# A retention layer with a ternary feed-forward part on one core: loads moved in the line, one product moved to a later slot, one step of the tail moved on VectorE

## The chip, the cores and the metric

One core of a Trainium2 chip runs the whole program. The metric is the device time of one execution in microseconds (us). PE is the matrix engine (TensorE), PEld its weight loads, DVE is VectorE, ACT is ScalarE, POOL is GpSimd, SP is SyncE. SP and ACT issue the DMAs, each on a queue of its own (q1 is SP's, q10 ACT's).

## The reference

One layer on x of shape (4, 512, 128), all in float32:

```
x = layernorm(x + attention(x, Wq, Wk, Wv, Wo, gn_weight, gn_bias))
x = layernorm(x + ffn(x, fast_b, w_fc, w_proj, u, v, gate))

attention: q, k, v = x Wq^T, x Wk^T, x Wv^T in 16 heads of 8; rotary on q and k
           out = ((q k^T / sqrt(8)) * decay) v,  decay[n, m] = gamma_h^(n-m) for m <= n, else 0
           out = per-head norm of out * gn_weight + gn_bias;  out Wo^T
ffn:       bitlinear(x, w) = x (ternary(w / scale) * scale)^T, scale = mean |w| of a row
           h = bitlinear(x, w_fc) + gate * (x v^T fast_b^T u^T)
           bitlinear(relu(h)^2, w_proj)
```

## The kernel before, in words

The 2048 rows of x are 16 tiles of 128 rows, four to a batch entry. The attention is computed without scores: for each tile the outer products of k and v of all heads (kv, 896 columns of which a head has 7 times 8) are summed along the rows by a matrix product with a triangle of ones (`running_sums`, in two halves: heads 0 to 8 in bank_cum[0], heads 9 to 15 in bank_cum[1]), then multiplied with q (`times_q`) and summed (`sum_d`). Decay sits in the rotary tables, and a small state carries what earlier tiles of a batch entry left (`add_state`, `state_out`, `inter`).

The tiles run through a pipeline of 16 slots. In slot s the engines begin tile s, do the head norm of tile s-1, the output projection of tile s-2, the hidden layer of tile s-3 and the second feed-forward product of tile s-4. Each engine has its own program, written out by hand, in which the calls of a slot stand in a fixed order; an engine that waits holds everything behind it in its own program. Semaphores named s_... count steps done and ld_... count loads (16 for a load that has landed).

What the change touches:

- SP issues, in this order: x^T of tile 0, the k half and the q half of rotary table 0, x^T of tile 1, table 1, x^T of tiles 2 and 3, table 2, the feed-forward weights `ffn_in`, table 3, then the rows of x (`x_sb`) and x^T batch by batch (lines 287 to 306).
- ACT issues at its start `w_vc` (Wv and a centring matrix), `w_qk`, the masks in two pieces (the triangle `tri` with `row_centre`, then the identity `ident` with `blocks`), and `w_on` (Wo and the head norm's factors); it issues `small` (u, v, fast_b and the gate) behind its copy of the folded value weights (lines 404 to 410 and 525).
- The start has a path of its own. k of tile 0 is projected into bank_state, q into bank_qkv. DVE does k's rotary (`k_first`), q's rotary (`rotary(0)`), then heads 0 to 8 of tile 0's outer product (`outer_first`); POOL sums q's rotary (`rotary_sum(0)`) and does the other heads (`outer(0)`).
- Weights are prepared in the first slots. `out_weights` (line 1048) multiplies Wo by row_centre on PE at the end of slot 0, ACT copies it (`out_weights_out`, line 569), `norm_factors` (line 564) needs w_on. `fast_weights` (line 1059) is the product of the low rank matrices, copied by `fast_out` (line 578). `weight_sums` (line 533) takes the mean absolute weights from ffn_in. `project_v(3)` on PE waits for the copy of out_weights, since both use bank_y. In slot 2 `proj_weights` waits for fast_out.
- The feed-forward part of the last five tiles (11 to 15: ta, tb, tc, td, te) is finished behind the slots in an order of its own. `relu_squared` squares the hidden layer on DVE (the last tile in two halves, `relu_squared_last`), `ffn_residual` makes z of a tile (line 765), ACT squares z and takes the root of the sum (`layer_norm_root`, lines 484 and 487), DVE takes the reciprocal (line 742), and POOL, or DVE for the last tile, scales the rows for the store.

Of the kernel before, what the change touches and what calls it, by code (L numbers as in the profile page):

```python
# [78 lines left out]
def build(nc, x_t, x_rows, w_qk, w_v_centre, w_o_norm, w_ffn, small, consts, out):  # L79
# [7 lines left out]
    with ctx:  # L87
# [188 lines left out]
        @block.sync  # L276
        def _(sp):
            def load_x(b):
                tiles = slice(TPB * b, TPB * (b + 1))
                sp.dma_start(xT[:, tiles, :].rearrange("c t p -> c (t p)"), x_t[:, b * T:(b + 1) * T]).then_inc(ld_x[b], 16)  # L280

            out_v = out.rearrange("b (j p) c -> (b j) p c", p=P)
            def load_table(j):
                piece = slice(j * N_ROT, (j + 1) * N_ROT)
                sp.dma_start(tables_sb[:, piece], consts[:, piece]).then_inc(ld_tables[j], 16)

            sp.dma_start(xT[:, 0, :], x_t[:, 0:P]).then_inc(ld_x_first, 16)
            by_part = lambda ap: ap.rearrange("p (f g c) -> p f g c", f=2, g=2)
            for part, landed in ((1, ld_table_k), (0, ld_tables[0])):
                sp.dma_start(by_part(tables_sb[:, 0:N_ROT])[:, :, part, :],  # L290
                             by_part(consts[:, 0:N_ROT])[:, :, part, :]).then_inc(landed, 16)
            sp.dma_start(xT[:, 1, :], x_t[:, P:2 * P]).then_inc(ld_x_second, 16)
            load_table(1)
            sp.dma_start(xT[:, 2:TPB, :].rearrange("c t p -> c (t p)"), x_t[:, 2 * P:T]).then_inc(ld_x[0], 16)
            load_table(2)
            sp.dma_start(ffn_in[:, :], w_ffn).then_inc(ld_ffn, 16)
            load_table(3)
            def load_rows(b):
                tiles = slice(TPB * b, TPB * (b + 1))
                sp.dma_start(x_sb[:, tiles, :].rearrange("p t c -> p (t c)"),  # L300
                             x_rows[:, b * T:(b + 1) * T]).then_inc(ld_rows[b], 16)

            load_rows(0)
            for b in range(1, B):
                load_x(b)
                load_rows(b)
            for t in range(NT):
                if t < tz:
                    sp.wait_ge(s_x2_act, t + 1)
                elif t < te:  # L310
                    sp.wait_ge(s_x2, t - tz + 1)
                else:
                    sp.wait_ge(s_x2_last, 1)
                sp.dma_start(out_v[t], x2[:, t % 4, :]).then_inc(stored[t % 4], 16)
            for n in range(4):
                sp.wait_ge(stored[n], 16 * NT // 4)
# [3 lines left out]
        def _(pool):  # L320
# [48 lines left out]
            def layer_norm_2_scale(t):  # L369
# [4 lines left out]
                if t >= 4:  # L374
                    pool.wait_ge(stored[t % 4], 16 * (t // 4))
                nc.gpsimd.tensor_scalar(x2[:, t % 4, :], z[:, t % 4, :], row_1_rstd(t), row_2_rstd(t),
                                        ALU.mult, ALU.mult).then_inc(s_x2, 1)

            rotary_sum(0)
            outer(0)  # L380
            rotary_sum(1)
            outer(1)
            for s, t1, t2, t3, t4 in slots():
# [19 lines left out]
        def _(act):  # L403
            act.dma_start(w_vc_sb[:, :], w_v_centre).then_inc(ld_vc, 16)
            act.dma_start(wqkvT[:, 0:2 * C], w_qk).then_inc(ld_qk, 16)
            act.dma_start(masks_sb[:, 0:2 * P], consts[:, n_tables:n_tables + 2 * P]).then_inc(ld_tri, 16)
            act.wait_ge(s_eps, 1)
            act.activation(root_warm[:, :], eps_sb[:, :], ACT.Sqrt).then_inc(s_warm, 1)
            act.dma_start(masks_sb[:, 2 * P:n_masks], consts[:, n_tables + 2 * P:n_tables + n_masks]).then_inc(ld_masks, 16)
            act.dma_start(w_on_sb[:, :], w_o_norm).then_inc(ld_on, 16)  # L410

            def qT_out(t):
                n = later(t)
# [108 lines left out]

            act.wait_ge(s_wv_ps, 1)
            act.activation(wqkvT[:, 2 * C:2 * C + CV], bank_y[:, 0:CV], ACT.Copy).then_inc(s_wv, 1)
            act.dma_start(small_sb[:, :], small).then_inc(ld_small, 16)
            v_out(0)
            v_out(1)
            v_out(2)
            def weight_sums():
# [25 lines left out]
            def centre_scaled():  # L555

                act.wait_ge(s_limits, 4)
                act.wait_ge(ld_tri, 16)
                act.activation(spread[:, :], row_centre, ACT.Copy, scale=w_scale[:, MH:MH + 1]).then_inc(s_spread, 1)

            def norm_factors():
# [13 lines left out]
            def fast_out():  # L575
                act.wait_ge(ld_small, 16)
                act.wait_ge(s_fbv_ps, 1)
                act.activation(fbv[:, :], bank_h[0:RANK, 0:C], ACT.Copy, scale=gate_sb).then_inc(s_fbv, 1)
# [1 line left out]
            act.wait_ge(s_ones, 1)  # L580
            norm_factors()
            out_weights_out()
            fast_out()
            weight_sums()
            for s, t1, t2, t3, t4 in slots():
                attends = s % TPB >= 1
                if 1 <= s < NT - 2:
                    v_out(s + 2)
                if attends:
                    qT_out(s)  # L590
                if t1 is not None:
                    group_norm_square(t1)
                if t4 is not None:
                    relu_square(t4)
                if t_split <= s + 1 < NT:
                    split_high(s + 1)
                if t2 is not None:
                    oT_out(t2)
                if t3 is not None:
                    yT_out(t3)  # L600
                if s == NT - 1:
                    roots(0, H, t1, None, None)
                if attends:
                    inter_out(s)
                if s >= 6:
                    layer_norm_2_scale(s - 6)
                if s == NT - 1:
                    yT_out(tb)
                    group_norm_square(te)
                    oT_out(td)  # L610
                    relu_out(ta)
                    roots(0, H, te, None, None)
                    relu_out(tb)
                    yT_out(tc)
                if s == 2:
                    fc_marks(0, 4)
                    act.wait_ge(s_w2_ps, 1)
                    act.activation(w2T[:, :, :].rearrange("p m c -> p (m c)"), bank_h[:, :], ACT.Copy).then_inc(s_w2, 1)
                if t4 is not None:
                    row_square(t4, 1)  # L620
                if t2 is not None:
                    row_square(t2, 0)
                if s == NT - 1:
                    roots(H, H + 2, t1, t2, t4)
                    oT_out(te)
                elif t1 is not None:
                    roots(0, H + (t2 is not None) + (t4 is not None), t1, t2, t4)
                if s == 2:
                    fc_marks_scaled(0, 4)
                if s == 3:  # L630
                    act.wait_ge(s_w1_ps, 1)
                    act.activation(w1T[:, :], bank_h[:, :], ACT.Copy).then_inc(s_w1, 1)
                if t3 is not None and s < NT - 1:
                    relu_out(t3)
                if s == 1:
                    out_weights_norm_out()
                    weight_signs(1)
                    centre_scaled()
                    weight_signs(0)
# [15 lines left out]
        def _(dve):  # L655
            def rotary(t):
# [4 lines left out]
                if t < TPB:  # L661
                    dve.wait_ge(ld_tables[t], 16)
                if t == 0:
                    rotary_part(bank_qkv[:, 0:C], 0).then_inc(s_rot, 1)
                    return
                qk_ps = bank_qkv[:, 0:2 * C]
                nc.vector.tensor_tensor(out=rot_c[:, i, :], in0=qk_ps, in1=by_token[:, j, 0:2 * C], op=ALU.mult)  # L667
# [46 lines left out]
            def state_out(t):  # L714

                n = earlier(t)
                dve.wait_ge(s_state_ps, n)
                if later(t) >= 2:
                    dve.wait_ge(s_inter_ps, later(t) - 1)
# [103 lines left out]

            nc.vector.memset(pe_warm[:, :], 0.0).then_inc(s_pe_warm, 1)
            k_first()
            rotary(0)
            outer_first()
            rotary(1)
            dve.wait_ge(ld_tri, 16)
            nc.vector.tensor_copy(tri_r[:, :], tri).then_inc(s_tri, 1)  # L830
            dve.wait_ge(ld_masks, 16)
            for s, t1, t2, t3, t4 in slots():
                if s == 0:
                    times_q(0, 0)
# [38 lines left out]
            layer_norm_rstd(ta, 1)  # L873
            relu_squared(td)
            layer_norm_rstd(tb, 1)
            relu_squared_last()
            layer_norm_rstd(te, 0)
            ffn_residual(tc)
            ffn_residual(td)
            layer_norm_rstd(tc, 1)  # L880
            ffn_residual(te)
# [6 lines left out]
        def _(pe):  # L888
            def project_qkv(t):
                if t == 2 or (t >= TPB and t % TPB == 0):  # L890
                    pe.wait_ge(ld_x[t // TPB], 16)
                if t == 1:
                    pe.wait_ge(ld_x_second, 16)
                pe.wait_ge(s_rot, t)
                if t >= 8:
                    pe.wait_ge(s_z, t - 7)
                pe.matmul(bank_qkv[:, 0:2 * C], xT[:, t, :], wqkvT[:, 0:2 * C], start=True, stop=True).then_inc(s_qkv_ps, 1)  # L897
# [17 lines left out]
            def project_first():  # L915
# [3 lines left out]
                pe.wait_ge(ld_qk, 16)  # L919
                pe.matmul(bank_state[:, 0:C], xT[:, 0, :], wqkvT[:, C:2 * C], start=True, stop=True).then_inc(s_k_first_ps, 1)  # L920
                project_v(0)
                pe.matmul(bank_qkv[:, 0:C], xT[:, 0, :], wqkvT[:, 0:C], start=True, stop=True).then_inc(s_qkv_ps, 1)
                warm(1)

            def warm(n, place=bank_h):
# [118 lines left out]

            def out_weights():
                pe.wait_ge(ld_on, 16)
                pe.wait_ge(s_vm, 3)
                pe.matmul(bank_y[:, 0:C], w_o, row_centre, start=True, stop=True).then_inc(s_wo_plain_ps, 1)

# [37 lines left out]
            for s, t1, t2, t3, t4 in slots():  # L1087
# [31 lines left out]
                    hidden(t3)  # L1119
                if s == 0:  # L1120
                    out_weights()
                    fast_weights()
                if s == 1:
                    out_weights_norm()
            o_transpose(td)
            hidden(tb)
# [56 lines left out]
```

## Time and profile before

| | us |
|---|---|
| median of 3 runs | 95.19 |
| lowest, highest | 93.27, 95.35 |
| the profiled execution | 93.72 |
| its span, first to last instruction | 91.9 |
| PE busy | 83.7 (91%) |
| DVE, ACT busy | 70.3 (76%), 70.2 (76%) |
| POOL busy | 61.7 (67%) |

The mean granted clock of PE is 0.989. HBM reads are 4.29 MB; nearly all loads move in the first 16 us, in which the DMA engines are busy without a gap. The span of a profile starts at its first instruction, and the times in rows are us from there. In a row of the timeline an "x2" merges that many instructions; the entry in brackets is how long the engine stood idle before and what ended that.

### The profile page before, as it was taken

What the parts mean: (1) busy time and instruction counts of PE and PEld (TensorE: products, weight loads), DVE (VectorE), ACT (ScalarE), POOL (GpSimd) and SP (SyncE); (2) the same over time, 40 slices, a digit from 0 to 9 for tenths busy, and PEclk for the clock granted to TensorE, in tenths of its full rate; (3) what the DMA queues carried; (4) which work ended last, traced back from release to release, by engine and by line L of the source; (5) the groups of instructions that cost most, each with busy time, mean ns of one, the idle gap of its engine ahead of it and who ended that gap; (6) DMA issues with size and microseconds to landing.
All of it is one profiled execution on the core that took longest, in us unless ns stands there. A gap on an engine that the chain in (4) does not pass through costs nothing.

```text
span 91.9 us, 2188 instructions
## 1 busy us (share of the span) xinstructions
PE 83.7 (91%) x552; PEld 69.3 (75%) x552; DVE 70.3 (76%) x184; ACT 70.2 (76%) x266; POOL 61.7 (67%) x71
## 2 busy tenths in 40 slices
PE   5969899999999999999999999999999999899900
PEld 5855556563749898988889897979796969799800
DVE  0076889989597788989797979897979688846731
ACT  0611498698366869899898989998989897979680
POOL 2027999777989897979998898999895511011130
PEclk9999999999999999999999999999999999999995
DMA  0999995000000000101010101010000101010202
GB/s 19 296 252 360 329 382 226 0 0 7 7 0 0 0 0 0 32 7 29 0 29 4 29 7 29 4 29 12 16 8 24 35 0 29 0 29 7 57 11 75
DMA packets 5627, 5.47 MB, mean 59 GB/s; under 512 B 608, under 2 KB 4192, under 8 KB 5616
## 3 DMA queue, kind: packets, MB, share of 16 engines
q1 hardware_dynamic: 4864, 4.72, 16.3%
q10 hardware_dynamic: 752, 0.62, 2.1%
q8 instruction: 5, 0.08, 0.4%
q14 instruction: 6, 0.05, 0.2%
HBM read 4.29 MB, written 1.05 MB: 58 GB/s over the span
## 4 chain that ended last, share of the span: by engine, by line
POOL 27%; PE 19%; issue 18%; ACT 6%; DVE 6%; POOLq 1%; DVEq 0%; ACTq 0%
POOL kv L350 15%; POOL qk L332 7%; POOL og_n L365 4%; DVE o_sb L711 2%; PE bank_qkv L1041 2%; PE bank_cum L1041 2%; ACT squares L484 2%; PE bank_cum L952 2%; PE bank_y L989 1%; ACT row_sd L487 1%; PE bank_state L1041 1%; ACT fc_mark L552 1%; PE bank_h L1072 1%; PE bank_io L973 1%; PE bank_tr L958 1%
## 5 line engine op out<-in xcount | busy, mean ns | idle before, releaser
L350 POOL TENSOR_TENSOR kv<-qk,vm 128x896 f32<-128x896 f32 (+1 forms) x16 | 27.0, 1686 | 0.4
L702 DVE TENSOR_TENSOR prod<-bank_cum,qk 128x504 f32<-128x504 f32 (+1 forms) x32 | 19.7, 616 | 0.6 <-PE bank_cum L952 0.5
L711 DVE TENSOR_REDUCE o_sb<-prod 128x112 f32<-128x1008 f32 (+1 forms) x16 | 18.6, 1165 | 0.1
L332 POOL TENSOR_TENSOR qk<-rot_c,rot_s 128x256 f32<-128x256 f32 (+1 forms) x16 | 11.8, 738 | 8.7 <-DVE rot_s L678 5.3
L952 PE MATMUL bank_cum<-kv,masks_sb 128*128 128x392 f32 (+1 forms) x42 | 17.6, 515 | 0.0
L358 POOL TENSOR_TENSOR kv_lo<-kv,kv_hi 128x504 fp32r<-128x504 f32 x11 | 13.9, 1265 | 2.7 <-ACT kv_hi L432 2.5
L1041 PE MATMUL bank_qkv<-w2T,r 128*128 128x128 f32 x96 | 12.9, 278 | 0.0
L1007 PE MATMUL bank_h<-yT,w1T 128*128 128x128 f32 x96 | 12.7, 275 | 0.0
L1041 PEld LDWEIGHTS bank_qkv<-w2T,r 128*128 128x128 f32 x96 | 11.7, 192 | 0.1
L1007 PEld LDWEIGHTS bank_h<-yT,w1T 128*128 128x128 f32 x96 | 11.7, 192 | 0.0
L897 PE MATMUL bank_qkv<-wqkvT,xT 128*128 128x256 f32 x30 | 9.3, 391 | 0.9 <-DMA xT<-in_x_t 0.9
L952 PEld LDWEIGHTS bank_cum<-kv,masks_sb 128*128 128x128 f32 x42 | 7.5, 189 | 2.7 <-issue 1.9
L365 POOL TENSOR_TENSOR og_n<-o_sb,rstds 128x112 f32<-128x112 f32 x15 | 6.3, 421 | 4.2 <-DVE rstds L737 4.2
L765 DVE SCALAR_TENSOR_TENSOR z<-bank_qkv,rstds,y 128x128 f32<-128x128 f32 x11 | 3.9, 350 | 6.3 <-PE bank_qkv L1041 6.3
L776 DVE SCALAR_TENSOR_TENSOR y<-bank_y,vm,x_sb 128x128 f32<-128x128 f32 x16 | 5.5, 344 | 3.0 <-PE bank_y L989 3.0
L478 ACT ACTIVATE vm<-bank_y 128x113 f32<-128x113 f32 x16 | 4.1, 258 | 4.3 <-PE bank_y L912 4.3
L912 PEld LDWEIGHTS bank_y<-wqkvT,xT 128*128 128x128 f32 x32 | 5.8, 190 | 1.5 <-issue 0.9
L521 ACT ACTIVATE r<-relu 128x512 f32<-128x512 f32 x11 | 7.0, 634 | 0.0
L507 ACT ACTIVATE relu<-bank_h 128x512 f32<-128x512 f32 x12 | 7.0, 580 | 0.0
L432 ACT ACTIVATE kv_hi<-kv 128x504 fp32r<-128x504 f32 x11 | 6.9, 625 | 0.0
L667 DVE TENSOR_TENSOR rot_c<-bank_qkv,tables_sb 128x256 f32<-128x256 f32 x15 | 6.1, 404 | 1.0 <-DMA tables_sb<-in_consts 1.0
L989 PE MATMUL bank_y<-woT,oT 113*128 113x128 f32 x32 | 6.4, 280 | 0.3 <-issue 0.3
(131 smaller groups left out, 197.3 us busy)
## 6 DMA issues: line engine op xcount, KB each, us to landing
x_sb<-in_x_rows SPq DMA_DIRECT2D x4, 256.0 KB, 7.6
out_x<-x SPq DMA_DIRECT2D x16, 64.0 KB, 1.5
tables_sb<-in_consts SPq DMA_DIRECT2D x3, 256.0 KB, 5.7
xT<-in_x_t SPq DMA_DIRECT2D x3, 256.0 KB, 7.6
ffn_in<-in_w_ffn SPq DMA_DIRECT2D x1, 512.0 KB, 6.9
tables_sb<-in_consts SPq DMA_DIRECT2D x2, 128.0 KB, 3.5
xT<-in_x_t SPq DMA_DIRECT2D x2, 64.0 KB, 3.3
wqkvT<-in_w_qk ACTq DMA_DIRECT2D x1, 128.0 KB, 3.2
```

The costliest lines, as they stand in the source:

```text
L332: nc.gpsimd.tensor_tensor(out=qk[:, t % 3, 0:n], in0=rot_c[:, t % 2, 0:n], in1=rot_s[:, t % 2, 0:n], op=ALU.add).then_inc(s_qk, 1)
L350: nc.gpsimd.tensor_tensor(out=kv[:, i, h0 * DE * DH:KV].rearrange("p (h e d) -> p h e d", h=H - h0, e=DE), in0=k_b, in1=v_b, op=ALU.mult). ...
L358: nc.gpsimd.tensor_tensor(out=kv_lo[:, t % 2, :], in0=kv[:, t % 3, 0:HALF], in1=kv_hi[:, t % 2, :].bitcast(f32), op=ALU.subtract).then_inc ...
L365: nc.gpsimd.tensor_tensor(out=v_heads(og_n[:, :]), in0=v_heads(o_sb[:, t % TPB, :]), in1=head_rstd(t).unsqueeze(2).to_broadcast([P, H, DE] ...
L507: act.activation(relu[:, t % 2, :], hidden_bank(t)[:, :], ACT.Relu).then_inc(s_relu, 1)
L702: nc.vector.tensor_tensor(out=dst, in0=sums, in1=q_b, op=ALU.mult).then_inc(s_prod, 1)
L711: nc.vector.tensor_reduce(out=o_sb[:, j, :], in_=groups(t)[:, :, 0:DH + (j >= 1)], axis=AX.X, op=ALU.add).then_inc(s_o, 1)
L897: pe.matmul(bank_qkv[:, 0:2 * C], xT[:, t, :], wqkvT[:, 0:2 * C], start=True, stop=True).then_inc(s_qkv_ps, 1)
L952: pe.matmul(bank_cum[n][:, 0:KV - HALF if n else HALF], tri, kv[:, t % 3, n * HALF:KV if n else HALF], start=True, stop=True).then_inc(s_c ...
L989: pe.matmul(bank_y[:, 0:C], oT[:, :], woT[:, :], start=True, stop=True).then_inc(s_y_ps, 1)
L1007: last = pe.matmul(hidden_bank(t)[:, m * P:(m + 1) * P], w1T[:, m * P:(m + 1) * P], yT[:, t % 2, :], start=True, stop=True)
L1041: last = pe.matmul(ffn_place(t), r2[:, t % 2, m * P:(m + 1) * P], w2T[:, m, :], start=(m == 0), stop=(m == MH - 1))
```

## The change

- On SP, x^T of tile 1 is issued ahead of the q half of table 0.
- ACT issues at its start only the triangle (128 columns). w_on, the other masks (row_centre, ident, blocks: 368 columns) and small are issued behind v_out(0), in that order. The waits for the masks move: DVE's from ahead of the slots into state_out of tile 0, ACT's centre_scaled waits for the masks, PE's out_weights does too.
- q of tile 0 goes into bank_cum[1] and not bank_qkv, and PE no longer waits for tile 0's rotary before it projects tile 1. DVE does outer_first ahead of rotary(0), POOL does outer(0) ahead of rotary_sum(0).
- fast_weights on PE and fast_out on ACT move from slot 0's end into slot 1.
- In the tail on DVE, z of tile 13 (`ffn_residual(tc)`) is made ahead of the last square.

```diff
             sp.dma_start(xT[:, 0, :], x_t[:, 0:P]).then_inc(ld_x_first, 16)
             by_part = lambda ap: ap.rearrange("p (f g c) -> p f g c", f=2, g=2)
-            for part, landed in ((1, ld_table_k), (0, ld_tables[0])):
+            def load_table_part(part, landed):
                 sp.dma_start(by_part(tables_sb[:, 0:N_ROT])[:, :, part, :],
                              by_part(consts[:, 0:N_ROT])[:, :, part, :]).then_inc(landed, 16)
+
+            load_table_part(1, ld_table_k)
             sp.dma_start(xT[:, 1, :], x_t[:, P:2 * P]).then_inc(ld_x_second, 16)
+            load_table_part(0, ld_tables[0])
             load_table(1)
...
+            outer(0)
             rotary_sum(0)
-            outer(0)
             rotary_sum(1)
             outer(1)
...
-            act.dma_start(masks_sb[:, 0:2 * P], consts[:, n_tables:n_tables + 2 * P]).then_inc(ld_tri, 16)
+            act.dma_start(masks_sb[:, 0:P], consts[:, n_tables:n_tables + P]).then_inc(ld_tri, 16)
             act.wait_ge(s_eps, 1)
             act.activation(root_warm[:, :], eps_sb[:, :], ACT.Sqrt).then_inc(s_warm, 1)
-            act.dma_start(masks_sb[:, 2 * P:n_masks], consts[:, n_tables + 2 * P:n_tables + n_masks]).then_inc(ld_masks, 16)
-            act.dma_start(w_on_sb[:, :], w_o_norm).then_inc(ld_on, 16)
...
             act.activation(wqkvT[:, 2 * C:2 * C + CV], bank_y[:, 0:CV], ACT.Copy).then_inc(s_wv, 1)
+            v_out(0)
+            act.dma_start(w_on_sb[:, :], w_o_norm).then_inc(ld_on, 16)
+            act.dma_start(masks_sb[:, P:n_masks], consts[:, n_tables + P:n_tables + n_masks]).then_inc(ld_masks, 16)
             act.dma_start(small_sb[:, :], small).then_inc(ld_small, 16)
-            v_out(0)
             v_out(1)
             v_out(2)
...
                 act.wait_ge(s_limits, 4)
-                act.wait_ge(ld_tri, 16)
+                act.wait_ge(ld_masks, 16)
                 act.activation(spread[:, :], row_centre, ACT.Copy, scale=w_scale[:, MH:MH + 1]).then_inc(s_spread, 1)
...
             out_weights_out()
-            fast_out()
             weight_sums()
...
                 if s == 1:
+                    fast_out()
                     out_weights_norm_out()
...
                 if t == 0:
-                    rotary_part(bank_qkv[:, 0:C], 0).then_inc(s_rot, 1)
+                    rotary_part(bank_cum[1][:, 0:C], 0).then_inc(s_rot, 1)
                     return
...
             def state_out(t):
                 n = earlier(t)
+                if t == 0:
+                    dve.wait_ge(ld_masks, 16)
                 dve.wait_ge(s_state_ps, n)
...
             k_first()
+            outer_first()
             rotary(0)
-            outer_first()
             rotary(1)
             dve.wait_ge(ld_tri, 16)
             nc.vector.tensor_copy(tri_r[:, :], tri).then_inc(s_tri, 1)
-            dve.wait_ge(ld_masks, 16)
...
             layer_norm_rstd(tb, 1)
+            ffn_residual(tc)
             relu_squared_last()
             layer_norm_rstd(te, 0)
-            ffn_residual(tc)
             ffn_residual(td)
...
                 if t == 1:
                     pe.wait_ge(ld_x_second, 16)
-                pe.wait_ge(s_rot, t)
+                else:
+                    pe.wait_ge(s_rot, t)
...
-                pe.matmul(bank_qkv[:, 0:C], xT[:, 0, :], wqkvT[:, 0:C], start=True, stop=True).then_inc(s_qkv_ps, 1)
+                pe.matmul(bank_cum[1][:, 0:C], xT[:, 0, :], wqkvT[:, 0:C], start=True, stop=True).then_inc(s_qkv_ps, 1)
...
             def out_weights():
                 pe.wait_ge(ld_on, 16)
+                pe.wait_ge(ld_masks, 16)
                 pe.wait_ge(s_vm, 3)
...
                 if s == 0:
                     out_weights()
+                if s == 1:
                     fast_weights()
-                if s == 1:
                     out_weights_norm()
```

## Rows read from the trace of the kernel before

**Rows 1.** The page, part 4: share of the chain by engine.

```profile
POOL 27%; PE 19%; issue 18%; ACT 6%; DVE 6%; POOLq 1%; DVEq 0%; ACTq 0%
```

**Rows 2.** Timeline of the first 18 us, DMA issues: start, us, queue, line, tile.

```profile
2.65 0.43 SPq L285 DMA_DIRECT2D tables_sb<-in_consts  x1
2.67 0.45 ACTq L410 DMA_DIRECT2D w_on_sb<-in_w_o_norm  x1
...
4.08 0.43 SPq L296 DMA_DIRECT2D ffn_in<-in_w_ffn  x1
4.43 0.38 ACTq L525 DMA_DIRECT2D small_sb<-in_small  x1
...
5.02 0.63 SPq L300 DMA_DIRECT2D x_sb<-in_x_rows  x1
...
5.69 0.66 SPq L280 DMA_DIRECT2D xT<-in_x_t  x1
```

**Rows 3.** The page, part 6: KB of each load, median us from issue to landing.

```profile
x_sb<-in_x_rows SPq DMA_DIRECT2D x4, 256.0 KB, 7.6
...
ffn_in<-in_w_ffn SPq DMA_DIRECT2D x1, 512.0 KB, 6.9
...
w_vc_sb<-in_w_v_centre ACTq DMA_DIRECT2D x1, 120.0 KB, 2.6
...
w_on_sb<-in_w_o_norm ACTq DMA_DIRECT2D x1, 65.0 KB, 5.0
small_sb<-in_small ACTq DMA_DIRECT2D x1, 41.1 KB, 6.4
```

**Rows 4.** DMA queues in the stretch 7 to 8 us: packets, MB, share of 16 engines.

```profile
DMA packets 181, 0.30 MB, mean 302 GB/s; under 512 B 22, under 2 KB 66, under 8 KB 181
...
q1 hardware_dynamic: 177, 0.30, 91.8%
q10 hardware_dynamic: 4, 0.00, 0.6%
```

**Rows 5.** Timeline of slots 0 and 1: start, us, engine, line, tile.

```profile
10.05 0.30 PEld L1048 LDWEIGHTS bank_y<-masks_sb,w_on_sb 128*128 128x128 f32 x2
...
10.59 0.28 ACT L569 ACTIVATE wo_plain<-bank_y 128x128 f32<-128x128 f32 x1 [0.49 <-PE bank_y L1048]
...
11.15 0.70 PE L897 MATMUL bank_qkv<-wqkvT,xT 128*128 128x256 f32 x2
...
11.58 0.29 ACT L533 ACTIVATE w_magnitude<-ffn_in 128x128 f32<-128x128 f32 x1
...
11.93 0.41 DVE L667 TENSOR_TENSOR rot_c<-bank_qkv,tables_sb 128x256 f32<-128x256 f32 x1
```

**Rows 6.** Timeline of the start: v_out(0), outer_first, the rotary of tile 1.

```profile
5.25 0.27 ACT L478 ACTIVATE vm<-bank_y 128x113 f32<-128x113 f32 x1 [0.56 <-PE bank_y L912]
...
6.15 0.68 DVE L751 TENSOR_TENSOR kv<-qk,vm 128x504 f32<-128x504 f32 x1
...
7.61 0.42 DVE L667 TENSOR_TENSOR rot_c<-bank_qkv,tables_sb 128x256 f32<-128x256 f32 x1 [0.79 <-DMA tables_sb<-in_consts]
```

**Rows 7.** Timeline of the tail, from the second product of tile 13.

```profile
83.49 1.06 PE L1041 MATMUL bank_cum<-w2T,r 128*128 128x128 f32 x8
...
85.03 0.16 DVE L742 RECIPROCAL row_rstd<-row_sd 128x1 f32<-128x1 f32 x1
...
85.45 0.90 DVE L799 TENSOR_TENSOR r<-relu 128x256 f32<-128x256 f32 x2 [0.26 <-ACT relu L514]
...
86.19 0.29 ACT L487 ACTIVATE row_sd<-row_sq,eps_sb 128x1 f32<-128x1 f32 x1
...
86.69 0.35 DVE L765 SCALAR_TENSOR_TENSOR z<-bank_cum,rstds,y 128x128 f32<-128x128 f32 x1
...
87.08 0.40 ACT L484 ACTIVATE squares<-z,rstds 128x128 f32<-128x128 f32 x1 [0.59 <-DVE z L765]
...
87.80 0.39 ACT L484 ACTIVATE squares<-z,row_rstd 128x128 f32<-128x128 f32 x1
```

## Prediction

> **What bounds the kernel now.** I read the chain that ended last first. POOL holds 27% of it, PE 19%, and 18% is issue time [rows 1]: no engine owns the span. The middle is a loop of sixteen slots in which POOL, DVE, ACT and PE hand each tile on in a fixed order. A delay or a gain that enters before slot 2 is therefore carried to the end; there is no slack in the loop to absorb it. So only two stretches matter for this change: the start up to slot 1, and the tail after the last slot.
>
> For the start the reader should look at the loads. The issue rows give the order in which SP and ACT ask for their DMAs [rows 2], and the page gives how long each then takes to land [rows 3]. A load of 120 KB asked for at the very beginning takes 2.6 us; 41.1 KB asked for at 4.43 takes 6.4, because some two megabytes have been asked for before it.
>
> The important reading is in what order the two queues are served. `table_1` (SP, 2.65) and `w_on` (ACT, 2.67) were asked for together; w_on took 5.0 us, so it landed at 7.67, though it is a quarter of the size. After that ACT's queue holds only `small`, asked for at 4.43. If the queues took turns, it would go next. Yet between 7 and 8 us q10 (ACT's) moved 4 packets, 0.6% of the engines' time, while q1 (SP's) had 91.8% [rows 4]. small landed at 4.43 + 6.4 = 10.83, beside ffn_in, which SP had asked for just before it, at 4.08 + 6.9 = 10.98. The two queues behave like one line in order of issue. That is the reading on which the forecast rests.
>
> In slot 0 and 1 the reader sees PE's `out_weights` at 10.05, ACT's copy of it at 10.59, PE's projection of tile 3 at 11.15, ACT's weight sums at 11.58 and DVE's rotary of tile 3 at 11.93 [rows 5]. Everything in slot 1 hangs on these.
>
> **The change, part by part.**
>
> *First loads.* x^T of tile 1 moves ahead of the second half of table 0, and three ACT loads leave the front of the line (the masks but for the triangle, 184 KB, w_on 65 KB, small 41.1 KB: 290 KB). At the 302 GB/s of the stretch from 7 to 8 us [rows 4] that is 0.96 us less ahead of every later SP load. Table 1, for which DVE now idles 0.79 us up to 7.61 [rows 6], comes at about 6.7.
>
> *q of tile 0 in its own bank, k's outer product ahead of q.* PE no longer waits for tile 0's rotary before tile 1, and on DVE the 0.68 us outer product at 6.15 goes ahead of q's two rotary multiplications [rows 6]. POOL's order is turned the same way. With the earlier table these bring slot 0 forward by 0.4 to 0.8 us. They count only if nothing else holds slot 1.
>
> *Masks and w_on issued behind v_out(0).* This is the part that sets the sum. v_out(0) starts at 5.25 [rows 6]. I let the first issue begin as that activation starts, and an issue takes 0.38 to 0.45 us [rows 2], so w_on is asked for at about 5.27, the masks at 5.7, small at 6.15. In the line they stand behind x_sb's first block (SP, 5.02) and beside x^T of batch 1 (SP, 5.69) [rows 2]. Such blocks take 7.6 us to land [rows 3], so they come at 12.6 and 13.3 now, and 0.96 earlier, at 11.65 and 12.35, with 290 KB out of the way. Behind the first, w_on and masks (249 KB, 0.82 us at the same rate) give 12.5; if the 256 KB of x^T are served first, 13.2. I take 12.8, as two loads issued at the same moment come side by side (table_1 and w_on).
>
> Who waits for that? PE's out_weights now waits for the masks, because it multiplies by row_centre. Behind it in PE's order stand the projection of tile 3, tile 1's transpose and running sums: all of slot 1. DVE's state_out(0) waits as well, and behind it the rotary of tile 3. ACT's norm_factors (w_on) and out_weights_out wait, and behind them the weight sums.
>
> Now the sum. out_weights starts at 12.8 in place of 10.05. ACT's wo_plain follows 0.54 later (10.59 - 10.05), takes 0.28, and the weight sums begin as it ends: 13.6 instead of 11.58 [rows 5], that is +2.0. The projection of tile 3 used to come 1.10 behind out_weights, mostly because PE waited for small (landed at 10.83) in fast_weights. That product is now in slot 1, so the projection follows after its own 0.30 us of weight load, at 13.1 instead of 11.15: +1.95. The rotary of tile 3 comes 0.78 behind it (11.93 - 11.15), at 13.9: +1.95. Three chains meet in slot 1 and all are late by about the same. I take **+1.9 us**, a little under, since the earlier slot 0 leaves DVE and POOL free when the load lands. What is gained earlier is lost in this wait.
>
> Its bounds: with the landing at 12.5 it is +1.6, at 13.2 +2.3. From the other side, if the load comes before PE asks for it (10.05 less slot 0's gain, about 9.5), the wait costs nothing, and the next limit is ffn_in at 10.98 [rows 3] in place of 11.58 for the weight sums: -0.6.
>
> *The low rank product in slot 1.* PE's product and ACT's copy of it move behind the roots of slot 1. Nothing needs them before slot 2's proj_weights, and small, which under the forecast lands at about 13.7, is there by then. The cost is nothing, and about 0.3 us, a copy such as wo_plain's 0.28 [rows 5], if ACT has no slack there.
>
> *z of tile 13 ahead of the last square.* In the tail DVE runs the reciprocal of tile 12 at 85.03, the last squares, a reciprocal, and only at 86.69 the z of tile 13, whose product PE had finished at 83.49 + 1.06 = 84.55. ACT had taken its last root before that at 86.19 and then stood idle until 87.08 [rows 7]. From there three squares with their roots follow at 0.72 us each (87.08 to 87.80), and behind them only the last scale and store. With the z at about 85.2, ACT can go on right behind the root begun at 86.19, at about 86.45: 0.63 us earlier. The next square would come at 87.17; the z of tile 14, which takes the place of tile 13's at 86.69, is done by 87.05. So the whole rest moves: **-0.63 us**. DVE's last squares start up to 0.1 us later behind the z, which is off this path. Bounds: -0.4 (if the z of tile 15 becomes late by 0.2) to -0.7.
>
> **The sum:** 93.72 (the profiled execution: span 91.9 and 1.8 around it) + 1.9 - 0.63 = **95.0 us**, 1.4% more. The three runs shown are 93.27, 95.19 and 95.35, with a median 1.47 above the profiled execution; on that median the same sum would be 96.5.
>
> **Rivals.**
>
> *The loads take turns.* If ACT's queue gets its share as soon as it asks, w_on and the masks need 2.6 us from issue as the first load did [rows 3], and their 249 KB at half of 302 GB/s 1.65 us: 5.27 + 2.6 + 1.65 = 9.5. Then PE hardly waits, the weight sums start with ffn_in (-0.6, DVE's and POOL's gain of 0.4 to 0.8 fits beside it), and the time is 93.72 - 0.6 - 0.63 = **92.5**. For it: q10 and q1 do move in the same microseconds early on. Against it: small's wait [rows 4]. The point from which the whole turns from slower to faster is a landing at 11.4: weight sums 0.63 late, which the tail gives back. I give it 0.22. The Trainium skill (DMA: Bandwidth & Descriptors, "Queues, rings and completion order") states this as the rule: each DMA engine goes round between the queues that have work and changes after a packet. By that rule the time would be the 92.5 of this rival. The trace speaks against it in the stretch from 7 to 8 us, where ACT's queue had one load to give and was passed over.
>
> *Late, but partly.* The masks land between 10.5 and 12, because w_on and masks pass the x blocks in part. The weight sums are then off by -0.3 to +1.2 us, and the time is 92.8 to 94.3, around **93.5**. For it: loads of the two queues issued at one time overlap. Against it: none has passed an earlier one. 0.15.
>
> *The tail's gain does not come.* If the order on DVE delays the last squares and with them PE's last product, the three squares end as now: 93.72 + 1.9 = **95.6**. Against it: DVE has 0.26 us idle ahead of the squares at 85.45 [rows 7], so the 0.35 us z delays them by 0.1 at most. It is in the forecast's range.
>
> **How the numbers follow.** The forecast has 0.63: its own range is 94.5 (landing 12.4) to 96.1 (landing 13.4, the tail giving 0.4). Turns have 0.22, partly late 0.15. The runs shown lie 2% apart, which is also about what a measurement can tell from no change. Over 2% slower is above 95.6 on the profile's scale, a quarter to a third of the forecast: 0.2. Over 2% faster is below 91.85, half of the turns' case with the spread of the runs: 0.13. Within 2%: 0.67. The range goes from 92.1 (turns, with most of its spread) to 96.6 (forecast, in a run like the median).
>
> **What would show it.** Right: in the changed profile the masks land 6.5 us or more after issue; PE stands idle before out_weights for about 3 us with the masks' DMA as releaser; the weight sums start at 13.4 or later; in the tail ACT runs from the last tile's root into tile 13's square without the 0.6 us gap. Wrong: out_weights runs before 10.5, and the weight sums wait for ffn_in instead; then the line in order of issue is the step that failed. If the start is late as said and the end is not, the loop had slack after all.

## The result and the profile after

The changed kernel takes 97.94 us (median of 4 runs, 97.37 to 99.21), the kernel before 94.23 in the runs beside it. The ratio is 1.044, with an interval of 1.039 to 1.049: slower by 4.4%. The ratio leaves out runs that lie over 1.5% above the fastest of their kernel (99.21 of the changed one), so it is not the quotient of the two medians. The profiled execution of the changed kernel took 98.19 us with a span of 96.3; the one of before had 93.72 and 91.9. The span is 4.4 us longer, and the question is where these 4.4 us come in.

The loads first: issues between 4 and 6.6 us of the changed kernel, with KB of each and the us from issue to landing; the last row is x_sb's first block alone, asked for at 5.02.

```profile
ffn_in<-in_w_ffn SPq DMA_DIRECT2D x1, 512.0 KB, 6.9
...
xT<-in_x_t SPq DMA_DIRECT2D x1, 256.0 KB, 8.9
masks_sb<-in_consts ACTq DMA_DIRECT2D x1, 184.0 KB, 8.0
w_on_sb<-in_w_o_norm ACTq DMA_DIRECT2D x1, 65.0 KB, 7.0
...
x_sb<-in_x_rows SPq DMA_DIRECT2D x1, 256.0 KB, 7.9
```

Two stretches of the queues in the changed kernel, 6 to 9 us and then 10 to 12 us, as packets, MB and share of the 16 engines. In the first, q10 has no row: ACT's queue moved nothing, though w_on had been asked for at 5.60 and the masks at 5.98.

```profile
q1 hardware_dynamic: 406, 0.88, 93.6%
...
q1 hardware_dynamic: 266, 0.49, 68.8%
q10 hardware_dynamic: 227, 0.23, 34.7%
```

Next, the timeline of slots 0 to 2 of the changed kernel. The lines answer to those of before [rows 2, 5, 6]; the first number of a row is its start, of an issue row the moment of the request. Line numbers have moved by three to six: out_weights is L1054 now, the projection L902, the rotary L670, the weight sums L536, the running sums L957.

```profile
5.54 0.64 SPq L280 DMA_DIRECT2D xT<-in_x_t  x1
5.60 0.34 ACTq L527 DMA_DIRECT2D w_on_sb<-in_w_o_norm  x1
5.98 0.70 ACTq L528 DMA_DIRECT2D masks_sb<-in_consts  x1
...
7.07 0.42 DVE L670 TENSOR_TENSOR rot_c<-bank_qkv,tables_sb 128x256 f32<-128x256 f32 x1
...
9.77 0.42 DVE L670 TENSOR_TENSOR rot_c<-bank_qkv,tables_sb 128x256 f32<-128x256 f32 x1 [1.06 <-DMA tables_sb<-in_consts]
...
13.97 0.28 DVE L725 TENSOR_TENSOR state<-bank_state,masks_sb 128x112 f32<-128x112 f32 x1 [1.78 <-DMA masks_sb<-in_consts]
14.04 0.46 PE L1054 MATMUL bank_y<-masks_sb,w_on_sb 128*128 128x128 f32 x2 [3.36 <-issue]
14.33 0.60 PE L902 MATMUL bank_qkv<-wqkvT,xT 128*128 128x256 f32 x2
14.71 0.30 ACT L536 ACTIVATE w_magnitude<-ffn_in 128x128 f32<-128x128 f32 x1
14.96 0.42 DVE L670 TENSOR_TENSOR rot_c<-bank_qkv,tables_sb 128x256 f32<-128x256 f32 x1 [0.72 <-PE bank_qkv L902]
15.35 2.91 PE L957 MATMUL bank_cum<-kv,masks_sb 128*128 128x504 f32 x4
...
21.45 0.41 DVE L670 TENSOR_TENSOR rot_c<-bank_qkv,tables_sb 128x256 f32<-128x256 f32 x1
```

The masks are asked for at 5.98 and take 8.0 us: they land at 13.98. In that moment DVE's state_out(0), which waited for them, starts, and PE's out_weights right behind it, after 3.36 us without work. (The timeline puts PE's wait down to "issue"; the DVE row beside it names the load.) Everything in slot 1 follows: the weight sums at 14.71 instead of 11.58, the rotary of tile 3 at 14.96 instead of 11.93 [rows 5], 3.03 us late.

Then a second loss. The running sums behind it take 2.91 us. Rows of before that do not stand ahead of the prediction: the running sums of slot 1 and the rotary of tiles 4, 5 and 15:

```profile
12.00 1.67 PE L952 MATMUL bank_cum<-kv,masks_sb 128*128 128x504 f32 x4
...
16.85 0.42 DVE L667 TENSOR_TENSOR rot_c<-bank_qkv,tables_sb 128x256 f32<-128x256 f32 x1
...
20.84 0.41 DVE L667 TENSOR_TENSOR rot_c<-bank_qkv,tables_sb 128x256 f32<-128x256 f32 x1
...
65.20 0.41 DVE L667 TENSOR_TENSOR rot_c<-bank_qkv,tables_sb 128x256 f32<-128x256 f32 x1
```

The same four products took 1.67 us. The stretches of the changed kernel show what differs; the columns are the stretch and its length, busy us of PE, PEld, DVE, ACT and POOL, then PE's granted clock, the DMA share and GB/s.

```profile
10.50:14.00 3.50, 0.17 (x2) 0.00 (x0) 1.69 (x4) 0.48 (x2) 2.46 (x2) 1.00 1.05 366
14.00:15.30 1.30, 1.24 (x7) 0.90 (x8) 0.58 (x2) 0.77 (x6) 0.00 (x0) 1.00 0.91 337
15.30:18.30 3.00, 3.00 (x8) 1.50 (x7) 1.29 (x5) 1.65 (x10) 2.29 (x2) 0.55 0.09 33
18.30:20.00 1.70, 1.70 (x10) 1.12 (x9) 1.70 (x7) 0.96 (x4) 0.17 (x1) 0.78 0.00 0
```

PE is idle from 10.7 to 14.0, and from 15.3 to 18.3 its granted clock is 0.55: most of that stretch ran at 1.2 and not 2.4 GHz, just when PE had all the late work of slot 1 before it. By the rotary of tile 4 the delay is 21.45 - 16.85 = 4.60 us. From tile 5 on it hardly changes: 25.71 - 20.84 = 4.87 us there, and 70.08 - 65.20 = 4.88 us at tile 15. The rows of the changed kernel:

```profile
25.71 0.41 DVE L670 TENSOR_TENSOR rot_c<-bank_qkv,tables_sb 128x256 f32<-128x256 f32 x1
...
70.08 0.41 DVE L670 TENSOR_TENSOR rot_c<-bank_qkv,tables_sb 128x256 f32<-128x256 f32 x1
```

Last the tail, answering to [rows 7]:

```profile
90.29 0.35 DVE L770 SCALAR_TENSOR_TENSOR z<-bank_cum,rstds,y 128x128 f32<-128x128 f32 x1
90.56 0.87 DVE L804 TENSOR_TENSOR r<-relu 128x256 f32<-128x256 f32 x2
...
91.27 0.29 ACT L488 ACTIVATE row_sd<-row_sq,eps_sb 128x1 f32<-128x1 f32 x1
91.47 0.39 ACT L485 ACTIVATE squares<-z,rstds 128x128 f32<-128x128 f32 x1
...
92.18 0.39 ACT L485 ACTIVATE squares<-z,row_rstd 128x128 f32<-128x128 f32 x1
```

z of tile 13 stands at 90.29, ahead of the last squares, and ACT's square starts 0.20 us after the last tile's root has started, with no idle entry. From root to this square it was 87.08 - 86.19 = 0.89 us before: 0.69 us are gained here. The root itself is 91.27 - 86.19 = 5.08 late.

So the 4.4 us are: +3.03 up to the rotary of tile 3 (the load), +1.57 from there to the rotary of tile 4 (mostly the clock, as the run with PE kept busy shows below), +0.48 up to the last root, -0.69 in the tail.

### The profile page after: what moved, and what is told of

Same layout as the page of the kernel before. It is cut to its first block, busy times and chain, and to the rows that moved or that the text cites. A ratio compares the mean times of both kernels' runs of the same rounds, so it can differ in the third digit from the quotient of the medians.

```text
span 96.3 us, 2188 instructions
## 1 busy us (share of the span) xinstructions
PE 85.9 (89%) x552; PEld 70.8 (73%) x552; DVE 70.7 (73%) x184; ACT 70.3 (73%) x266; POOL 61.3 (64%) x71
## 4 chain that ended last, share of the span: by engine, by line
PE 36%; POOL 25%; issue 19%; DMA 7%; DVE 5%; ACT 4%; POOLq 1%; DVEq 0%; ACTq 0%
POOL kv L353 14%; PE bank_cum L957 8%; DMA w_on_sb<-in_w_o_norm 7%; POOL qk L335 7%; POOL og_n L368 3%; PE bank_h L932 3%; DVE o_sb L714 2%; PE bank_qkv L1046 2%; PE bank_y L917 2%; PE bank_cum L1046 2%; PE bank_qkv L902 2%; PE bank_tr L963 2%; PE bank_y L994 2%; ACT squares L485 2%; PE bank_io L978 1%
## 5 line engine op out<-in xcount | busy, mean ns | idle before, releaser
L957 PE MATMUL bank_cum<-kv,masks_sb 128*128 128x392 f32 (+1 forms) x42 | 18.9, 551 | 0.0
L957 PEld LDWEIGHTS bank_cum<-kv,masks_sb 128*128 128x128 f32 x42 | 7.8, 196 | 3.4 <-issue 2.4
L368 POOL TENSOR_TENSOR og_n<-o_sb,rstds 128x112 f32<-128x112 f32 x15 | 5.7, 378 | 6.6 <-DVE rstds L742 6.5
L902 PE MATMUL bank_qkv<-wqkvT,xT 128*128 128x256 f32 x30 | 9.1, 384 | 0.9 <-DMA xT<-in_x_t 0.9
L670 DVE TENSOR_TENSOR rot_c<-bank_qkv,tables_sb 128x256 f32<-128x256 f32 x15 | 6.0, 403 | 1.8 <-DMA tables_sb<-in_consts 1.1
```

The source lines that it names most:

```text
L368: nc.gpsimd.tensor_tensor(out=v_heads(og_n[:, :]), in0=v_heads(o_sb[:, t % TPB, :]), in1=head_rstd(t).unsqueeze(2).to_broadcast([P, H, DE] ...
L957: pe.matmul(bank_cum[n][:, 0:KV - HALF if n else HALF], tri, kv[:, t % 3, n * HALF:KV if n else HALF], start=True, stop=True).then_inc(s_c ...
```

## The experiments

A ratio is the time over that of the kernel before in the same set of runs; the bracket behind it is its 95% interval.

Theory: the late loads stand in one line behind everything that SP asked for before them; the wait for them, and the clock that falls behind this wait, are the whole loss, and the tail gives back 0.7. Rivals: the reordered start or the moved product costs something too; the queues take turns and something else makes the masks late; the clock falls for another reason than PE's idle time.

**Loads back in front, rest of the change kept.** On ACT, in the changed kernel:

```diff
+            act.dma_start(masks_sb[:, P:n_masks], ...).then_inc(ld_masks, 16)
+            act.dma_start(w_on_sb[:, :], w_o_norm).then_inc(ld_on, 16)
...
-            act.dma_start(w_on_sb[:, :], w_o_norm).then_inc(ld_on, 16)
-            act.dma_start(masks_sb[:, P:n_masks], ...).then_inc(ld_masks, 16)
```

(behind the warming root, as before; small ahead of v_out(0), as before; row_centre now comes with the second piece of the masks)

> The changed kernel with w_on, the masks and small issued where they were before; the rest of the change stays. Theory (the late masks are the whole loss): PE finds the masks landed, the weight sums start with ffn_in at about 11.0, the tail's 0.7 us stays, and the time is 1.2 to 1.6 us under the kernel before (ratio 0.983 to 0.987). Rival (the other parts cost too, above all the low rank product in slot 1 or the outer products that now stand beside each other on DVE and POOL): the start gains nothing or loses 0.3 to 0.8 us, and the ratio is 0.992 to 1.002.

Ratio 0.994 (0.991 to 0.998). The loss is gone, so it came with the place of the three loads. But the theory's gain in the start did not come; the rival's number did. Timeline of this kernel:

```profile
7.53 0.42 DVE L670 TENSOR_TENSOR rot_c<-bank_qkv,tables_sb 128x256 f32<-128x256 f32 x1 [0.27 <-DMA tables_sb<-in_consts]
9.66 0.42 DVE L670 TENSOR_TENSOR rot_c<-bank_qkv,tables_sb 128x256 f32<-128x256 f32 x1 [0.38 <-DMA tables_sb<-in_consts]
```

With DVE and PE ready sooner, the rotary of tiles 1 and 2 waits for its table: at these two places the loads bind the start, not the order on the engines.

**Only the loads late,** in the kernel before, with the three waits for the masks where the change has them:

```diff
-            act.dma_start(masks_sb[:, 2 * P:n_masks], ...).then_inc(ld_masks, 16)
-            act.dma_start(w_on_sb[:, :], w_o_norm).then_inc(ld_on, 16)
...
+            v_out(0)
+            act.dma_start(w_on_sb[:, :], w_o_norm).then_inc(ld_on, 16)
+            act.dma_start(masks_sb[:, P:n_masks], ...).then_inc(ld_masks, 16)
             act.dma_start(small_sb[:, :], small).then_inc(ld_small, 16)
```

> The kernel before with only the loads moved behind v_out(0) (and the waits for them). Theory: masks land near 13.5, and as the low rank product is still at the end of slot 0, PE then waits for small too, to 14 or 14.5: 4.5 to 6 us slower, ratio 1.05 to 1.065. Rival (the loads cost little by themselves, the start's new order makes them late): ratio under 1.03.

Ratio 1.058 (1.048 to 1.068), as expected: this part alone costs at least as much as the whole change. PE stood idle longer (4.13 us), out_weights itself took 0.76 us instead of 0.46 in the changed kernel, and the stretch behind shows the clock down for all of it. Stretches as above:

```profile
14.00:15.50 1.50, 1.20 (x4) 0.62 (x4) 0.27 (x1) 0.28 (x1) 0.00 (x0) 0.50 1.02 373
15.50:18.30 2.80, 2.80 (x8) 2.09 (x8) 0.76 (x2) 2.45 (x14) 0.68 (x1) 0.50 0.20 73
18.30:20.00 1.70, 1.70 (x3) 0.70 (x3) 0.86 (x2) 0.00 (x0) 1.62 (x2) 0.50 0.00 0
```

**PE kept busy while it waits.** The changed kernel with 12 products on a tile of zeros, whose result nothing reads:

```diff
             def out_weights():
+                warm(12)
                 pe.wait_ge(ld_on, 16)
                 pe.wait_ge(ld_masks, 16)
```

> The changed kernel with twelve products of zeros into the free bank_h ahead of out_weights' wait; they add work whose result nobody reads. Theory (a part of the loss is that PE stands idle for 3.4 us and its clock is then granted at 0.55 between 15.3 and 18.3): the running sums of slot 1 take 1.7 us as in the kernel before and not 2.9, and the time is 1.2 to 1.6 us under the changed kernel (ratio to the kernel before 1.027 to 1.033). Rival (slow clock beside the path, ACT and DVE set slot 1): the time stays within 0.4 us of the changed kernel, ratio 1.04 or more.

Ratio 1.020 (1.012 to 1.028), median 95.7: more than half of the loss is gone, with the load still late, and more than expected. Stretches and the timeline of this kernel:

```profile
10.50:14.00 3.50, 3.12 (x26) 2.69 (x24) 1.43 (x3) 0.74 (x4) 2.79 (x3) 1.00 1.05 360
14.00:15.30 1.30, 1.28 (x6) 0.81 (x6) 0.76 (x2) 1.30 (x10) 0.29 (x1) 1.00 0.91 336
15.30:18.30 3.00, 2.97 (x17) 1.75 (x15) 2.70 (x10) 2.48 (x11) 2.17 (x2) 1.00 0.06 21
```

```profile
14.18 0.42 DVE L670 TENSOR_TENSOR rot_c<-bank_qkv,tables_sb 128x256 f32<-128x256 f32 x1 [0.72 <-PE bank_qkv L902]
...
14.55 1.67 PE L957 MATMUL bank_cum<-kv,masks_sb 128*128 128x504 f32 x4
...
19.24 0.42 DVE L670 TENSOR_TENSOR rot_c<-bank_qkv,tables_sb 128x256 f32<-128x256 f32 x1
```

The clock stays at 1.00 and the running sums are back at 1.67 us. From the rotary of tile 3 to that of tile 4 it takes 19.24 - 14.18 = 5.06 us, against 6.49 (21.45 - 14.96) in the changed kernel: 1.43 us are the price of the clock. The medians differ by 2.2; in this execution the masks also landed at 13.15 (5.95 + 7.2), 0.8 earlier. Whether that is chance is open: the 12 products touch no load, and ffn_in, asked for long before them, was 0.9 earlier too (4.07 + 6.0 = 10.07 against 10.98).

**SP asks for x's rows later.** If ACT's loads stand behind SP's in one line, holding back SP's issues must bring them forward, though nothing on ACT is touched. In the changed kernel, ahead of the first x rows (s_vm counts ACT's v copies):

```diff
+            sp.wait_ge(s_vm, 2)
             load_rows(0)
```

> The changed kernel, but SP issues the rows of x and the later x^T only after v_out(1), so that ACT's three loads stand ahead of them. Theory (both queues are served in the order in which loads were asked for): the masks land at 11.2 to 12.2 instead of 13.2 to 14.0, the slow clock goes with the shorter wait, and the time is 2.2 to 3.2 us under the changed kernel (ratio to the kernel before 1.008 to 1.02). Rival (the queues take turns, and ACT's loads are late for another reason, the issue on ACT): the masks still land 7 us or more after issue and the ratio stays at 1.04.

Ratio 1.007 (1.002 to 1.011), median 94.54: 3.4 us come back from one wait on SP, a little more than expected. Its profiled execution took 294.06 us, the nine others 93.95 to 96.14, so another execution was profiled:

> The kernel with SP's x rows held back until v_out(1), once more, for its profile. One line in order of issue: w_on and the masks land 2.3 to 4 us after issue, by 10 us in the span; PE's out_weights does not wait for them for more than 0.5 us; the granted clock shows no stretch near 0.55 behind slot 0; x_sb's first block and x^T of batch 1 land later than in the changed kernel. Turns between queues: the same 7 to 8 us as in the changed kernel, since SP's queue is as full with table 3 and ffn_in.

```profile
ffn_in<-in_w_ffn SPq DMA_DIRECT2D x1, 512.0 KB, 5.8
masks_sb<-in_consts ACTq DMA_DIRECT2D x1, 184.0 KB, 5.5
w_on_sb<-in_w_o_norm ACTq DMA_DIRECT2D x1, 65.0 KB, 5.2
```

w_on lands at 5.68 + 5.2 = 10.9, the masks at 6.05 + 5.5 = 11.55, 2.4 us earlier than in the changed kernel, and still behind ffn_in (4.08 + 5.8 = 9.9): the order of issue again. The landing by 10 and the short wait that were expected did not come in this execution (95.59 us, above the median of the kernel): PE waited 1.58 us, and the clock fell here too. This execution need not stand for the ratio: its mean granted clock is 0.982, and in the seven runs behind 1.007 it was 0.991 to 1.00. Stretches:

```profile
10.00:11.50 1.50, 0.01 (x1) 0.00 (x0) 1.47 (x2) 0.48 (x2) 1.42 (x3) 1.00 1.10 309
11.50:12.50 1.00, 0.89 (x4) 0.54 (x5) 0.30 (x2) 0.41 (x3) 1.00 (x1) 1.00 0.87 217
...
13.00:13.50 0.50, 0.50 (x2) 0.31 (x2) 0.28 (x1) 0.50 (x5) 0.36 (x2) 0.50 1.02 389
...
15.00:15.50 0.50, 0.50 (x2) 0.19 (x1) 0.50 (x2) 0.00 (x0) 0.50 (x1) 0.50 0.97 373
```

**The same loads on SP's queue, ahead of ffn_in.** The place in the line without the detour: w_on and the masks are issued by SP behind table 2, small behind table 3, everything else as changed.

```diff
             load_table(2)
+            sp.dma_start(w_on_sb[:, :], w_o_norm).then_inc(ld_on, 16)
+            sp.dma_start(masks_sb[:, P:n_masks], ...).then_inc(ld_masks, 16)
             sp.dma_start(ffn_in...)
             load_table(3)
+            sp.dma_start(small_sb[:, :], small).then_inc(ld_small, 16)
```

> The changed kernel with w_on and the masks on SP's queue between table 2 and ffn_in, small behind table 3. Theory (one line in order of issue, and nothing needs the masks before 9.5): the tables and x^T land 0.5 to 0.9 us earlier than in the kernel before, the masks at 9.3 to 10.0, PE does not wait, the weight sums start at about 11, and the time is 1.2 to 1.8 us under the kernel before (ratio 0.981 to 0.987), at or below e1. Rival (the early slot 0 is limited by other things than loads): the same as e1, 0.992 to 0.996.

Ratio 0.983 (0.974 to 0.992), median 92.63. Three kernels were then run together on one chip, each in 5 rounds: this one, the one with the loads in front, and the kernel before with only the low rank product in slot 1 and the new tail.

> The changed kernel with w_on, masks and small on SP's queue ahead of the x rows. 0.981 to 0.987 if the earlier figure holds: then the place in the line alone turns 1.044 into a gain, and it lies 0.7% or more below the kernel with the loads at the very front. If it was chance, all three lie at 0.988 to 0.994.

> The changed kernel with the three loads at their old places, beside the two kernels below on one chip. If the reordered start (q's bank, outer product ahead of q) costs something by itself, its ratio is 0.5% or more above that of the kernel with the low rank product and the tail alone. If the two earlier ratios (0.994 and 0.986) differed by chance, the two agree within 0.3%.

> The kernel before with the low rank product in slot 1 and the new tail, nothing else. Tail's 0.70 us of 93.7 gives 0.9925; 0.985 to 0.988 if the earlier figure holds.

Ratios: loads on SP's queue 0.989 (0.986 to 0.992), loads in front 0.994 (0.991 to 0.997), product and tail only 0.9945 (0.991 to 0.998). So the reordered start costs nothing that these runs can tell, and gains nothing with the loads in front. The loads in the middle of the line give a median of 92.6 us in both sets. The lead of 0.5% over the other two is less than was expected. All its six runs (92.36 to 92.86) lie below all twelve with the loads in front (92.88 to 93.69); against the product and tail alone it is not shown, as the intervals overlap and some of those runs (from 92.63) lie among its own. Timeline of the kernel with the loads on SP's queue, second set:

```profile
9.72 0.40 PE L1054 MATMUL bank_y<-masks_sb,w_on_sb 128*128 128x128 f32 x2
...
11.14 0.31 ACT L536 ACTIVATE w_magnitude<-ffn_in 128x128 f32<-128x128 f32 x1 [0.70 <-DMA ffn_in<-in_w_ffn]
...
11.89 0.42 DVE L670 TENSOR_TENSOR rot_c<-bank_qkv,tables_sb 128x256 f32<-128x256 f32 x1 [0.31 <-DMA tables_sb<-in_consts]
```

out_weights no longer waits; what is late next is ffn_in for the weight sums (0.70 us idle) and table 3 for the rotary (0.31 us). That fits the small gain; no run here removes these two waits.

**The small parts.** The tail alone, in the kernel before (z of tile 13 ahead of the last squares):

```diff
+            ffn_residual(tc)
             relu_squared_last()
             layer_norm_rstd(te, 0)
-            ffn_residual(tc)
```

> The kernel before with only z of tile 13 moved ahead of the last square. Theory: ACT's 0.6 us gap before the square of tile 13 closes and the whole is 0.6 to 0.7 us shorter, ratio 0.992 to 0.994. Rival (the last squares, PE's last product and the z of tile 15 move back with it): less than 0.2 us, ratio 0.998 to 1.002.

Ratio 0.985 (0.977 to 0.993), more than the 0.69 us of the profile (0.7%), but with a wide interval. In this kernel's own trace the square of tile 13 starts 85.97 - 85.77 = 0.20 us after the last tile's root, as in the changed kernel: the same 0.69 us. The tail with the low rank product in slot 1, first set:

```diff
-            fast_out()
...
                 if s == 1:
+                    fast_out()
...
+                if s == 1:
                     fast_weights()
-                if s == 1:
```

> The kernel before with two parts of the change: the low rank product in slot 1 and z of tile 13 ahead of the last square. Theory (with small landing at 10.8 the product in slot 0 holds up PE and the weight sums by 0.4 to 0.6 us, and slot 1 has room for it): 0.3 to 0.6 us faster than the tail alone, 1.1 to 1.3 us under the kernel before, ratio 0.985 to 0.988. Rival (in slot 1 it pushes woT and slot 2 back by as much): the same as the tail alone, ratio 0.992 to 0.994.

0.986 (0.978 to 0.994): no difference from the tail alone. In the second set the same kernel gave 0.9945, so ratios of two sets are good to about 1% and the tail's 0.7% lies between. The other way round, the loads in front with the product back in slot 0:

> As e1, and the low rank product back at the end of slot 0, so that only the order at the start (x^T of tile 1, q's bank, the outer products) and the tail differ from the kernel before. Theory (the product in slot 1 costs nothing, in slot 0 it makes PE wait for small until about 10.8): 0.4 to 0.7 us slower than e1. Rival (in slot 1 it stands on the path from PE over woT to slot 2): 0.3 us faster than e1 or more.

0.995 (0.991 to 0.998) against 0.994 in the same set, with medians 0.2 us apart: the product's place can't be told from nothing.

## Why the prediction was wrong

The result lies above the predicted range (92.1 to 96.6). The direction was right, and so was the first mechanism: loads that land late, and PE that waits for them. Two steps failed: the landing of the masks was mis-sized, and PE was taken to run at its old speed behind the wait. With the late load and the tail's gain alone the profiled time would be 93.72 + 3.03 - 0.69 = 96.06, still inside the range; what carried it out is the 1.57 + 0.48 us behind the rotary of tile 3, for which the sum had no term.

*The two queues behave like one line in order of issue.* This held for when ACT's loads began to move, and the chain of consequences with it: the masks landed more than 6.5 us after issue, PE stood idle about 3 us before out_weights, the projection of tile 3 followed 0.29 us behind it, and all three chains of slot 1 were late by about the same. It did not hold strictly for when loads landed. w_on, asked for at 5.60, landed at 12.60, ahead of x_sb's first block (5.02 + 7.9 = 12.92); the masks, asked for at 5.98, landed ahead of x^T of batch 1 (5.54 + 8.9 = 14.44). The prediction's "none has passed an earlier one" failed by a little in its own rows too, where small at 10.83 is ahead of ffn_in at 10.98. The rival in which the loads take turns is refuted twice: the masks came at 13.98, not 9.5, and moving SP's issues alone moved them, to 11.55. Of the rival "late, but partly", the passing came in part, but not the landing between 10.5 and 12.

From 6 to 9 us, where ACT's queue had been given work and moved none, the trace differs from the rule of the Trainium skill (DMA: Bandwidth & Descriptors, "Queues, rings and completion order") that an engine goes round between the queues with work. From 10 to 12 us, where q1 had 68.8% and q10 34.7%, it does not.

*Masks at 12.8.* This is the step that failed first: 13.98. The forecast took 0.96 us off the whole line because 290 KB had left its front, so x_sb's first block was to land at 11.65 and the masks 1.15 us behind it. The block landed at 12.92, 0.40 later than before (5.02 + 7.5 = 12.52 by its own row) and 1.27 later than forecast, and the masks 1.06 behind it. So the miss lies in the credit: ffn_in landed at 4.08 + 6.9 = 10.98, exactly as before [rows 3]. In three other executions with the loads late ffn_in came earlier: at 9.79 with only the loads late (4.09 + 5.7), at 9.88 with x's rows held back, at 10.07 with the 12 products (4.07 + 6.0). Yet the masks landed at 14.17 (5.97 + 8.2) in the first of these and at 13.15 in the last. The bounds of 12.5 to 13.2 were too narrow; why the same place in the line gives 13.15 to 14.17 stays open. That w_on and the masks come side by side with x^T of batch 1 was right. ACT's issue was 0.3 us later than assumed (w_on 5.60, not 5.27). So +1.9 became +3.03 at the rotary of tile 3, a gap of 1.1 us.

*A late engine runs at its old speed.* This was assumed without being said, and it cost another 1.43 us: behind PE's idle time the granted clock fell to its lower level. With PE kept busy, and the masks 0.8 us earlier in that execution, the median was 95.7, inside the range.

*There is no slack in the loop.* This held: the delay was 4.87 us at tile 5 and 4.88 at tile 15. Of the 0.48 us between the rotary of tile 4 and the last root, 0.27 came by tile 5 and 0.20 behind tile 15's rotary; what made them was not tested.

*The earlier start is lost in the wait.* Right that it adds nothing, wrong that only the wait takes it: with no wait it adds nothing either. With the loads in front the rotary of tile 1 started at 7.53 (7.61 before) and that of tile 2 at 9.66 (9.37 before), both idle for their tables.

*The low rank product in slot 1 costs nothing or 0.3.* Nothing measurable in either direction.

*The tail gives 0.63.* Measured in the profile: 0.69.

With the measured terms the sum is 93.72 + 3.03 + 1.57 + 0.48 - 0.69 = 98.1, against 98.19 for the profiled execution. As the terms are differences of the same two profiles, this shows only that nothing more is gained or lost behind the square of tile 13.

## What to carry to other kernels

Where two queues are served nearly as one line, as in these traces, a load is late by what any engine has asked for before it; put it in the line right ahead of the first load that is needed later than it, on whichever queue that is. When a change makes PE wait for some microseconds, look at the granted clock of the stretch behind the wait, not only at the wait: here the idle time cost 3.0 us and the slow clock behind it 1.4 more. A credit for bytes taken out of the line should be bounded by nothing at the low end until a landing in the middle of the line shows it: here ffn_in gained nothing in one execution and 0.9 to 1.2 us in three others.

## What the runs showed of the hardware

- PE's clock fell behind 3.36 us without work in the changed kernel and behind 1.58 us in the kernel with SP's rows held back, in both only after PE had started again; in the kernel with nothing but the loads late it was down as PE started. In the kernel with the 12 products it did not fall. Four running sums took 2.91 us in the changed kernel and 3.19 us in the other two, instead of 1.67.
- The landing of the same load in the same place of the line differed by about 1 us between executions of two kernels that issue the same loads in the same order: the masks at 13.98 and 13.15 (in the kernel with the 12 products), ffn_in at 10.98 and 10.07.
- POOL's part of tile 0's outer product took 1.35 us in the changed kernel. Timeline:

```profile
6.07 0.68 DVE L756 TENSOR_TENSOR kv<-qk,vm 128x504 f32<-128x504 f32 x1
6.12 1.35 POOL L353 TENSOR_TENSOR kv<-qk,vm 128x392 f32<-128x392 f32 x1 [5.12 <-DVE qk L689]
```

Before, it started at 7.10, after DVE's half had ended (6.15 + 0.68 [rows 6]), and took 0.86. Now both start together, DVE's is no slower, and POOL's ends 0.72 after it: as if it had waited for the other. The Trainium skill (SBUF — State Buffer, "Who interferes with whom") says that a DVE instruction with two inputs in SBUF contends with a GpSimd instruction that reads SBUF, and that the second to issue is blocked until the first is done; these rows agree, though spans on POOL are rough.
